# Selective scan: GpSimd multiplies four of sixteen states by their C row, with a third buffer for h

## The chip, the cores and the metric

The kernel runs on one core of one Trainium2 chip. Its time is the device time of one execution in microseconds (us); below, "the time" is the median of three such runs. Inside the core five engines work side by side, each with its own queue of instructions in a fixed order: TensorE (PE in the profile), VectorE (DVE), ScalarE (ACT), GpSimd (POOL) and SyncE (SP). They wait for each other through semaphores. An instruction that waits holds up everything behind it in its own queue, and nothing in the others.

## The reference, cut to what matters

The program is a two-layer decoder on 16 sequences of 128 tokens with 256 channels, in float32. The change touches one of its six stages, a selective state space scan with 16 states per channel:

```
Bm = einsum('bld,dn->bln', x, WB);  Cm = einsum('bld,dn->bln', x, WC)
delta = softplus(dt + dt_proj_bias);  A = -exp(A_log)
for each token t:
    h[b, d, n] = h * exp(delta_t[b, d] * A[d, n]) + delta_t * x_t[b, d] * B_t[b, n]
    y_t[b, d]  = sum over n of h[b, d, n] * C_t[b, n]
out = relu(y @ out_proj.T + out_proj_bias) + D * x
```

## The kernel before, in words

All of it is in `stage_s6`, in the block that follows line 1309. Channels lie on the 128 partitions, in two halves (CH = 2); the free axis holds four sequences of 128 tokens, so one tile is 128 x 1024. The 16 sequences make four groups (g), and each group passes through the 16 states (n, counted from 0). A unit k = 16 g + n is one state of one group; there are 64 units, and every engine runs through them in its own loop.

What a unit does, with the line of each step:

- TensorE spreads B's row of state n over the 128 partitions into the PSUM tile `b_bank` (`spread_b`, L1333), three units ahead, and C's row into `c_bank` (`spread_c`, L1340), one unit ahead. Each of these two tiles exists once.
- ScalarE makes the decay, exp(delta A), in PSUM (L1400, two instructions, two buffers by k), then copies the B row of unit k + 2 to SBUF (`keep_b`, L1391, eight buffers).
- GpSimd multiplies delta x by the copied B row (L1420) into `u`, which has four buffers.
- VectorE scans: h = h decay + u along the tokens (L1448), `h` with two buffers; then it multiplies h by `c_bank` (L1455) into `hc`, with two buffers.
- TensorE adds `hc` into the PSUM tile `y_bank` by four matmuls with the identity (`sum_states`, L1349).

The order in each queue is written out by hand. TensorE, at unit k: `spread_b(k + 3)`, `spread_c(k + 1)`, `sum_states(k)`. ScalarE, at unit k: the decay of k (which waits for the scan of k - 2, because of the two decay buffers), then `keep_b(k + 2)`. VectorE, at unit k: scan of k, product of k. The `spread_b` of a unit waits until the row before it has left `b_bank`; `spread_c(k + 1)` waits until VectorE has done its product k.

Some units carry more. At the second state of a group ScalarE copies the finished y of the group before out of `y_bank` (`keep_y`, L1381), and TensorE's first sum of the new group waits for it. At states 4 and 6 TensorE projects that y (`project`, L1356, four matmuls) into `b_bank`: it first waits until the B row that stands there has been copied, and ScalarE, one unit later, empties the bank with `relu` (L1386). After state 9 VectorE closes the group before with two instructions on two SBUF inputs (`finish`, L1437). The last group's projection, relu and finish stand behind the loop.

The lines of ScalarE on which much below rests:

```
last.then_inc(decayed, 1)
if k + AHEAD - 1 < UNITS:
    keep_b(k + AHEAD - 1)
```

They say that the decay of the next unit stands behind the copy of a B row, in one queue.

Of the kernel before, what the change touches and what calls it, by code (L numbers as in the profile page):

```python
# [14 lines left out]
ALU = mybir.AluOpType  # L15
# [4 lines left out]
P = 128  # L20
# [1118 lines left out]
def stage_s6(nc, x_proj, dt_proj, dt_bias, A_log, D_skip, out_proj, out_bias, XT, YT, ident, before):  # L1139
# [10 lines left out]
    with ExitStack() as ctx:  # L1150
# [159 lines left out]
        UNITS = NG * STATES  # L1310
        AHEAD = 3
        O_STEP, FINISH = (4, 6), 9
        u, b_rows = s.sb("u", [P, RING, CH, GT]), s.sb("b_rows", [P, 2 * RING, GT])
        h, hc = (s.sb(n, [P, 2, CH, GT]) for n in ("h", "hc"))
        y, r = s.sb("y", [P, CH, GT]), s.sb("r", [P, CH, GT])
        (b_made, c_made, b_kept, decayed, cleared, u_made, scanned, weighed, y_made, y_kept, o_made, o_kept, added) = (
            s.sem(n) for n in ("b_made", "c_made", "b_kept", "decayed", "cleared", "u_made", "scanned", "weighed",
# [1 line left out]
        decay = [s.ps(f"decay{k}", [P, CH, GT]) for k in range(2)]  # L1319
        b_bank, c_bank = s.ps("b_bank", [P, GT]), s.ps("c_bank", [P, GT])  # L1320
        y_bank = s.ps("y_bank", [P, CH, GT])

        with nc.Block() as block:

            @block.tensor
            def _(pe):
                def spread_b(k):

                    g, n = k // STATES, k % STATES
                    wait(pe, b_kept, k)  # L1330
                    if n > O_STEP[0] + AHEAD:
                        wait(pe, o_kept, CH * (g - 1) + (2 if n > O_STEP[1] + AHEAD else 1))
                    nc.tensor.matmul(b_bank[:, :], eye[:, n:n + 1].to_broadcast([2 * BC, P]),  # L1333
                                     parts[:, g * GT:(g + 1) * GT], start=True, stop=True).then_inc(b_made, 1)

                def spread_c(k):

                    g, n = k // STATES, k % STATES
                    wait(pe, weighed, k)
                    nc.tensor.matmul(c_bank[:, :], eye[:, STATES + n:STATES + n + 1].to_broadcast([2 * BC, P]),  # L1340
                                     parts[:, g * GT:(g + 1) * GT], start=True, stop=True).then_inc(c_made, 1)

                def sum_states(k):
                    g, n = k // STATES, k % STATES
                    if n == 0:
                        wait(pe, y_kept, g)
                    pe.wait_ge(weighed, k + 1)
                    for c in range(CH):
                        last = nc.tensor.matmul(y_bank[:, c, :], ident[:, :], hc[:, n % 2, c, :],  # L1349
                                                start=n == 0, stop=n == STATES - 1)  # L1350
                    last.then_inc(y_made, 1)

                def project(g, e, bank):
                    pe.wait_ge(y_kept, g + 1)
                    for c in range(CH):
                        last = nc.tensor.matmul(bank[:, :], WOT[:, c, e * P:(e + 1) * P], y[:, c, :],  # L1356
                                                start=c == 0, stop=c == CH - 1)
                    last.then_inc(o_made, 1)

                for k in range(AHEAD):  # L1360
                    spread_b(k)
                spread_c(0)
                for k in range(UNITS):
                    g, n = k // STATES, k % STATES
                    if k + AHEAD < UNITS:
                        spread_b(k + AHEAD)
                    if g and n in O_STEP:
                        pe.wait_ge(b_kept, k + AHEAD + 1)
                        project(g - 1, O_STEP.index(n), b_bank)
                    if k + 1 < UNITS:  # L1370
                        spread_c(k + 1)
                    sum_states(k)
                project(NG - 1, 0, b_bank)
                project(NG - 1, 1, c_bank)

            @block.scalar
            def _(act):
                def keep_y(g):
                    wait(act, o_made, CH * g)
                    act.wait_ge(y_made, (g + 1) * STATES)  # L1380
                    nc.scalar.activation(y[:, :, :], y_bank[:, :, :], ACT.Copy).then_inc(y_kept, 1)  # L1381

                def relu(g, e, bank):
                    wait(act, added, g)
                    act.wait_ge(o_made, CH * g + e + 1)
                    nc.scalar.activation(r[:, e, :], bank[:, :], ACT.Relu, bias=ob[:, e:e + 1]).then_inc(o_kept, 1)  # L1386

                def keep_b(k):
                    act.wait_ge(b_made, k + 1)
                    wait(act, u_made, k - 2 * RING + 1)  # L1390
                    nc.scalar.activation(b_rows[:, k % (2 * RING), :], b_bank[:, :], ACT.Copy).then_inc(b_kept, 1)  # L1391

                for k in range(AHEAD - 1):
                    keep_b(k)
                act.wait_ge(cleared, 2)
                for k in range(UNITS):
                    g, n = k // STATES, k % STATES
                    wait(act, scanned, k - 1)
                    for c in range(CH):
                        last = nc.scalar.activation(  # L1400
                            decay[k % 2][:, c, :].rearrange("p (b t) -> p b t", b=GB)[:, :, 1:T],
                            delta[:, c, GB * g:GB * g + GB, 1:T], ACT.Exp, scale=A[:, c, n:n + 1])
                    last.then_inc(decayed, 1)
                    if k + AHEAD - 1 < UNITS:
                        keep_b(k + AHEAD - 1)
                    if g and n - 1 in O_STEP:
                        relu(g - 1, O_STEP.index(n - 1), b_bank)
                    if g and n == 1:
                        keep_y(g - 1)
                keep_y(NG - 1)  # L1410
                relu(NG - 1, 0, b_bank)
                relu(NG - 1, 1, c_bank)

            @block.gpsimd
            def _(pool):
                for k in range(UNITS):
                    g, n = k // STATES, k % STATES
                    wait(pool, scanned, k - RING + 1)
                    pool.wait_ge(b_kept, k + 1)
                    nc.gpsimd.tensor_tensor(  # L1420
                        u[:, n % RING, :, :].rearrange("p c (b t) -> p c b t", b=GB),
                        dx[:, :, GB * g:GB * g + GB, :],
                        b_rows[:, k % (2 * RING), :].rearrange("p (b t) -> p b t", b=GB).unsqueeze(1)
                        .to_broadcast([P, CH, GB, T]), ALU.mult).then_inc(u_made, 1)

            @block.vector
            def _(dve):
                for k in range(2):
                    nc.vector.memset(decay[k][:, :, :].rearrange("p c (b t) -> p (c b) t", b=GB)[:, :, 0:1],
                                     0.0).then_inc(cleared, 1)  # L1430

                def finish(g):

                    dve.wait_ge(o_kept, CH * (g + 1))
                    here = slice(g * GB, g * GB + GB)
                    for c in range(CH):
                        last = nc.vector.scalar_tensor_tensor(  # L1437
                            YT[:, c, here, :], XT[:, c, here, :], skip[:, c:c + 1],
                            r[:, c, :].rearrange("p (b t) -> p b t", b=GB), ALU.mult, ALU.add)
                    last.then_inc(added, 1)  # L1440

                for k in range(UNITS):
                    g, n = k // STATES, k % STATES
                    dve.wait_ge(cleared, 2)
                    dve.wait_ge(decayed, k + 1)
                    dve.wait_ge(u_made, k + 1)
                    wait(dve, weighed, k - 1)
                    nc.vector.tensor_tensor_scan(  # L1448
                        h[:, n % 2, :, :].rearrange("p c t -> p (c t)"),
                        decay[k % 2][:, :, :].rearrange("p c t -> p (c t)"),  # L1450
                        u[:, n % RING, :, :].rearrange("p c t -> p (c t)"), 0.0, ALU.mult, ALU.add).then_inc(scanned, 1)
                    dve.wait_ge(scanned, k + 1)
                    dve.wait_ge(c_made, k + 1)
                    wait(dve, y_made, k - 1)
                    nc.vector.tensor_tensor(hc[:, n % 2, :, :], h[:, n % 2, :, :],  # L1455
                                            c_bank[:, :].unsqueeze(1).to_broadcast([P, CH, GT]),
                                            ALU.mult).then_inc(weighed, 1)
                    if g and n == FINISH:
                        finish(g - 1)
                finish(NG - 1)  # L1460
# [566 lines left out]
```

## Time and profile before

| what | value |
| --- | --- |
| median of three runs | 1882.17 us (1880.72 to 1896.48) |
| the profiled execution's own time | 1899.59 us |
| its span, first to last instruction | 1897.8 us |
| scan loop in it, first scan to last product | 964.28 to 1203.33 us |
| mean granted TensorE clock over the span | 0.87 of full speed |
| busy over the whole span | PE 74%, DVE 60%, POOL 40%, ACT 38% |

The shares of the whole span mix six stages with different limits, so they say little about this one. For the scan loop the profile is read in stretches of it, then by groups of instructions and waits, then instruction by instruction.

### The profile page before, as it was taken

The page shows a single profiled execution, that of the slowest core. Times are in us where ns is not written, and L with a number is a line of the kernel's source. Part 1 is how long each engine was busy: PE and PEld are TensorE (multiplying, and loading weights), DVE is VectorE, ACT ScalarE, POOL GpSimd, SP SyncE. Part 2 cuts the span into 40 slices and gives each one's busy share as a digit, 9 for nine tenths or more (in the row PEclk, how much of TensorE's full clock was granted, in tenths as well). Part 3 has the DMA queues.
Part 4 walks back from the last instruction along what each step waited for, and adds up shares of the span by engine and source line. Part 5 has one row for each costly group of instructions (what it writes and reads, how often), then busy time and mean ns, then how long its engine had stood idle before and what let it go on. Part 6 is the DMA issues. An engine that isn't in the chain of part 4 may idle for free. (4 is left out here: it accounts for less than half of the span.)

```text
span 1897.8 us, 21149 instructions
## 1 busy us (share of the span) xinstructions
PE 1410.0 (74%) x6771; PEld 1040.6 (55%) x6772; DVE 1143.3 (60%) x1542; ACT 714.3 (38%) x1541; POOL 750.0 (40%) x621
## 2 busy tenths in 40 slices
PE   4999999999971002304768888693269999999997
PEld 3888888888861001103323232373247777777776
DVE  4444444444448987889479999769943333333333
ACT  3344444444433224764455545232033232323221
POOL 2333233323103643182166666567323333334321
PEclk8999999999985555757789999786569999999999
DMA  6221102100000011000000000100110101010001
GB/s 190 55 45 45 37 10 44 44 0 0 0 1 0 0 39 42 0 0 0 13 0 0 1 1 0 45 1 0 46 45 1 46 1 46 1 46 1 0 1 45
DMA packets 38225, 42.31 MB, mean 22 GB/s; under 512 B 4881, under 2 KB 34497, under 8 KB 38017
## 3 DMA queue, kind: packets, MB, share of 16 engines
q1 hardware_dynamic: 38144, 41.30, 7.8%
q8 instruction: 43, 0.70, 0.2%
q14 instruction: 38, 0.30, 0.1%
HBM read 39.19 MB, written 2.10 MB: 22 GB/s over the span
## 5 line engine op out<-in xcount | busy, mean ns | idle before, releaser
L1886 POOL TENSOR_TENSOR moe_hidden_rest<-moe_hidden,moe_hidden_head 128x512 fp32r<-128x512 f32 x100 | 128.3, 1283 | 305.7 <-ACT moe_hidden_head L1857 305.7
L1925 DVE TENSOR_TENSOR moe_scaled<-moe_silu,moe_value_bank 128x512 f32<-128x512 f32 x100 | 68.8, 688 | 291.4 <-PE moe_value_bank L1812 291.4
L360 POOL TENSOR_TENSOR attn_probs<-attn_probs,attn_inverse_sums 128x512 f32<-128x512 f32 x64 | 66.7, 1042 | 352.0 <-DVE attn_inverse_sums L514 352.0
L1420 POOL TENSOR_TENSOR s_u<-s_dx,s_b_rows 128x1024 f32<-128x1024 f32 x64 | 151.5, 2370 | 88.7 <-ACT s_b_rows L1391 88.7
L1864 ACT ACTIVATE moe_silu<-moe_gate_bank 128x512 f32<-128x512 f32 x100 | 59.8, 598 | 335.8 <-PE moe_gate_bank L1812 335.8
L1448 DVE TENSOR_TENSOR_SCAN s_h<-s_decay,s_u 128x1024 f32<-128x1024 f32 x64 | 146.1, 2283 | 8.0 <-ACT s_decay L1400 8.0
L1349 PE MATMUL s_y_bank<-s_hc,all_ident 128*128 128x512 f32 x256 | 135.8, 655 | 2.5 <-ACT s_y L1381 1.5
L558 ACT ACTIVATE attn_probs<-attn_s_bank,attn_neg_max 128x128 f32<-128x128 f32 x256 | 90.6, 366 | 66.9 <-DVE attn_neg_max L507 66.9
L531 ACT ACTIVATE attn_probs_turned<-attn_t_bank 128x512 f32<-128x512 f32 x64 | 38.2, 597 | 165.5 <-PE attn_t_bank L398 165.5
L842 PE MATMUL ffn_back<-all_ident,all_y 128*128 128x128 f32 x32 | 7.3, 423 | 123.3 <-PEq L69 123.3
L500 DVE TENSOR_SCALAR attn_keys<-attn_k_bank,attn_bk 128x512 f32<-128x512 f32 x64 | 48.0, 751 | 72.3 <-PE attn_k_bank L379 72.3
L1810 PE MATMUL moe_y_bank<-moe_hidden_head,moe_weight_head 128*128 128x512 f32 x200 | 88.4, 442 | 0.9 <-POOL moe_hidden_rest L1886 0.9
L1400 ACT ACTIVATE s_decay<-s_delta,s_a 128x508 f32<-128x508 f32 x128 | 82.4, 680 | 6.6 <-DVE s_h L1448 6.6
L507 DVE TENSOR_REDUCE attn_neg_max<-attn_s_bank 128x4 f32<-128x512 f32 x64 | 44.3, 692 | 65.6 <-PE attn_s_bank L444 64.0
L1455 DVE TENSOR_TENSOR s_hc<-s_h,s_c_bank 128x1024 f32<-128x1024 f32 x64 | 78.1, 1221 | 6.3 <-DVE s_h L1448 3.5
L421 PE MATMUL attn_v_bank<-attn_weight_head,attn_xh 128*128 128x256 f32 x256 | 78.1, 305 | 5.1 <-PEq L69 5.1
L1053 PE MATMUL ffn_turn_bank<-all_identb,ffn_q 128*128 128x128 bf16 x128 | 10.9, 233 | 93.7 <-DVE ffn_q L1000 93.7
L1810 PE MATMUL moe_gate_bank<-moe_xh,moe_weight_head 128*128 128x512 f32 x200 | 79.1, 395 | 1.9 <-PEq L1669 1.8
L1563 POOL TENSOR_TENSOR conv_weighed<-conv_kv,conv_xt 128x128 f32<-128x128 f32 (+3 forms) x80 | 68.6, 901 | 25.2 <-DVE all_y L1587 14.7
L1812 PE MATMUL moe_gate_bank<-moe_xl,moe_weight_head 128*128 128x512 f32 x200 | 78.3, 392 | 0.0
L1811 PE MATMUL moe_gate_bank<-moe_xh,moe_weight_rest 128*128 128x512 f32 x200 | 78.3, 392 | 0.0
L1810 PE MATMUL moe_value_bank<-moe_xh,moe_weight_head 128*128 128x512 f32 x200 | 78.1, 390 | 0.0
(317 smaller groups left out, 4255.1 us busy)
## 6 DMA issues: line engine op xcount, KB each, us to landing
moe_raw<-in_moe_gate SPq DMA_DIRECT2D x5, 640.0 KB, 5.2
moe_raw<-in_moe_value SPq DMA_DIRECT2D x5, 640.0 KB, 6.6
moe_raw<-in_moe_down SPq DMA_DIRECT2D x5, 640.0 KB, 8.0
all_x<-in_x SPq DMA_DIRECT2D x4, 512.0 KB, 5.6
all_y<-in_ctx SPq DMA_DIRECT2D x1, 2048.0 KB, 12.5
attn_codes<-in_L_attn_wq_codes SPq DMA_DIRECT2D x8, 256.0 KB, 2.6
attn_scales<-in_L_attn_wq_scales SPq DMA_DIRECT2D x32, 64.0 KB, 3.4
attn_codes<-in_L_attn_wk_codes SPq DMA_DIRECT2D x8, 256.0 KB, 3.7
```

The costliest lines, as they stand in the source:

```text
L421: nc.tensor.matmul(v_bank[:, k * PW:(k + 1) * PW], XH[:, c, b, :], WH[:, w, 4 + c, :], start=c == 0, stop=False)
L558: last = nc.scalar.activation(PR[:, j, b, :], s_bank[:, b * T:(b + 1) * T], ACT.Exp, bias=NM[:, j, b:b + 1], accum_out=SM[:, j, b:b + 1])
L1349: last = nc.tensor.matmul(y_bank[:, c, :], ident[:, :], hc[:, n % 2, c, :], start=n == 0, stop=n == STATES - 1)
L1400: last = nc.scalar.activation(decay[k % 2][:, c, :].rearrange("p (b t) -> p b t", b=GB)[:, :, 1:T], delta[:, c, GB * g:GB * g + GB, 1:T], ...
L1420: nc.gpsimd.tensor_tensor(u[:, n % RING, :, :].rearrange("p c (b t) -> p c b t", b=GB), dx[:, :, GB * g:GB * g + GB, :], b_rows[:, k % (2 ...
L1448: nc.vector.tensor_tensor_scan(h[:, n % 2, :, :].rearrange("p c t -> p (c t)"), decay[k % 2][:, :, :].rearrange("p c t -> p (c t)"), u[:, ...
L1455: nc.vector.tensor_tensor(hc[:, n % 2, :, :], h[:, n % 2, :, :], c_bank[:, :].unsqueeze(1).to_broadcast([P, CH, GT]), ALU.mult).then_inc(w ...
L1810: nc.tensor.matmul(out, a_head, b_head, start=first, stop=False)
L1811: nc.tensor.matmul(out, a_rest, b_head, start=False, stop=False)
L1812: return nc.tensor.matmul(out, a_head, b_rest, start=False, stop=last)
L1886: nc.gpsimd.tensor_tensor(HL[:, r, :], hidden[:, r, :], HH[:, r, :].bitcast(F32), ALU.subtract).then_inc(hl_made, 1)
L1925: nc.vector.tensor_tensor(scaled[:, r, :], silu[:, r, :], value_bank[r][:, :], ALU.mult).then_inc(scaled_made, 1)
```

## The change

States 2, 5, 10 and 13 of every group are taken from VectorE: GpSimd makes their product with the C row. GpSimd reads it from SBUF, so ScalarE first copies the row out of `c_bank` into `c_row` (one buffer), at unit k + 1 behind the decay and the B row's copy; `spread_c` of the next unit waits for that copy in place of VectorE's product. GpSimd takes its product of unit k - 3 behind its `u` of unit k, and writes `hc_pool` (one buffer). TensorE sums such a state one unit later, behind that unit's own sum. `h` has three buffers in place of two, and a scan waits for the product of the unit three before it.

```diff
--- before.py
+++ after.py
@@ -1310,8 +1310,11 @@
         UNITS = NG * STATES
         AHEAD = 3
         O_STEP, FINISH = (4, 6), 9
+        POOLED = (2, 5, 10, 13)
         u, b_rows = s.sb("u", [P, RING, CH, GT]), s.sb("b_rows", [P, 2 * RING, GT])
-        h, hc = (s.sb(n, [P, 2, CH, GT]) for n in ("h", "hc"))
+        h, hc = s.sb("h", [P, 3, CH, GT]), s.sb("hc", [P, 2, CH, GT])
+        hc_pool, c_row = s.sb("hc_pool", [P, CH, GT]), s.sb("c_row", [P, GT])
+        c_kept, pooled = s.sem("c_kept"), s.sem("pooled")
         y, r = s.sb("y", [P, CH, GT]), s.sb("r", [P, CH, GT])
         (b_made, c_made, b_kept, decayed, cleared, u_made, scanned, weighed, y_made, y_kept, o_made, o_kept, added) = (
             s.sem(n) for n in ("b_made", "c_made", "b_kept", "decayed", "cleared", "u_made", "scanned", "weighed",
@@ -1320,6 +1323,25 @@
         b_bank, c_bank = s.ps("b_bank", [P, GT]), s.ps("c_bank", [P, GT])
         y_bank = s.ps("y_bank", [P, CH, GT])
 
+        def on_pool(k):
+            return k % STATES in POOLED
+
+        def on_pool_before(k):
+
+            return k // STATES * len(POOLED) + sum(n < k % STATES for n in POOLED)
+
+        def product_done(eng, k):
+
+            if k >= 0 and on_pool(k):
+                eng.wait_ge(pooled, on_pool_before(k) + 1)
+            elif k >= 0:
+                eng.wait_ge(weighed, k - on_pool_before(k) + 1)
+
+        def sums_before(k):
+
+            n, late = k % STATES, on_pool(k - 1)
+            return k + (1 if on_pool(k) else -1 if late else 0)
+
         with nc.Block() as block:
 
             @block.tensor
@@ -1336,7 +1358,10 @@
                 def spread_c(k):
 
                     g, n = k // STATES, k % STATES
-                    wait(pe, weighed, k)
+                    if k and on_pool(k - 1):
+                        pe.wait_ge(c_kept, on_pool_before(k))
+                    else:
+                        product_done(pe, k - 1)
                     nc.tensor.matmul(c_bank[:, :], eye[:, STATES + n:STATES + n + 1].to_broadcast([2 * BC, P]),
                                      parts[:, g * GT:(g + 1) * GT], start=True, stop=True).then_inc(c_made, 1)
 
@@ -1344,9 +1369,10 @@
                     g, n = k // STATES, k % STATES
                     if n == 0:
                         wait(pe, y_kept, g)
-                    pe.wait_ge(weighed, k + 1)
+                    product_done(pe, k)
                     for c in range(CH):
-                        last = nc.tensor.matmul(y_bank[:, c, :], ident[:, :], hc[:, n % 2, c, :],
+                        source = hc_pool[:, c, :] if on_pool(k) else hc[:, n % 2, c, :]
+                        last = nc.tensor.matmul(y_bank[:, c, :], ident[:, :], source,
                                                 start=n == 0, stop=n == STATES - 1)
                     last.then_inc(y_made, 1)
 
@@ -1369,7 +1395,10 @@
                         project(g - 1, O_STEP.index(n), b_bank)
                     if k + 1 < UNITS:
                         spread_c(k + 1)
-                    sum_states(k)
+                    if not on_pool(k):
+                        sum_states(k)
+                    if k and on_pool(k - 1):
+                        sum_states(k - 1)
                 project(NG - 1, 0, b_bank)
                 project(NG - 1, 1, c_bank)
 
@@ -1403,6 +1432,10 @@
                     last.then_inc(decayed, 1)
                     if k + AHEAD - 1 < UNITS:
                         keep_b(k + AHEAD - 1)
+                    if k and on_pool(k - 1):
+                        act.wait_ge(c_made, k)
+                        wait(act, pooled, on_pool_before(k - 1))
+                        nc.scalar.activation(c_row[:, :], c_bank[:, :], ACT.Copy).then_inc(c_kept, 1)
                     if g and n - 1 in O_STEP:
                         relu(g - 1, O_STEP.index(n - 1), b_bank)
                     if g and n == 1:
@@ -1413,7 +1446,7 @@
 
             @block.gpsimd
             def _(pool):
-                for k in range(UNITS):
+                def product(k):
                     g, n = k // STATES, k % STATES
                     wait(pool, scanned, k - RING + 1)
                     pool.wait_ge(b_kept, k + 1)
@@ -1423,6 +1456,22 @@
                         b_rows[:, k % (2 * RING), :].rearrange("p (b t) -> p b t", b=GB).unsqueeze(1)
                         .to_broadcast([P, CH, GB, T]), ALU.mult).then_inc(u_made, 1)
 
+                for k in range(UNITS + RING - 1):
+                    if k < UNITS:
+                        product(k)
+                    if k >= RING - 1 and on_pool(k - RING + 1):
+                        i = k - RING + 1
+                        pool.wait_ge(scanned, i + 1)
+                        pool.wait_ge(c_kept, on_pool_before(i) + 1)
+                        if on_pool_before(i):
+                            before_ = i - 1
+                            while not on_pool(before_):
+                                before_ -= 1
+                            pool.wait_ge(y_made, sums_before(before_) + 1)
+                        nc.gpsimd.tensor_tensor(hc_pool[:, :, :], h[:, i % 3, :, :],
+                                                c_row[:, :].unsqueeze(1).to_broadcast([P, CH, GT]),
+                                                ALU.mult).then_inc(pooled, 1)
+
             @block.vector
             def _(dve):
                 for k in range(2):
@@ -1444,17 +1493,19 @@
                     dve.wait_ge(cleared, 2)
                     dve.wait_ge(decayed, k + 1)
                     dve.wait_ge(u_made, k + 1)
-                    wait(dve, weighed, k - 1)
+                    product_done(dve, k - 3)
                     nc.vector.tensor_tensor_scan(
-                        h[:, n % 2, :, :].rearrange("p c t -> p (c t)"),
+                        h[:, k % 3, :, :].rearrange("p c t -> p (c t)"),
                         decay[k % 2][:, :, :].rearrange("p c t -> p (c t)"),
                         u[:, n % RING, :, :].rearrange("p c t -> p (c t)"), 0.0, ALU.mult, ALU.add).then_inc(scanned, 1)
-                    dve.wait_ge(scanned, k + 1)
-                    dve.wait_ge(c_made, k + 1)
-                    wait(dve, y_made, k - 1)
-                    nc.vector.tensor_tensor(hc[:, n % 2, :, :], h[:, n % 2, :, :],
-                                            c_bank[:, :].unsqueeze(1).to_broadcast([P, CH, GT]),
-                                            ALU.mult).then_inc(weighed, 1)
+                    if not on_pool(k):
+                        dve.wait_ge(scanned, k + 1)
+                        dve.wait_ge(c_made, k + 1)
+                        if k >= 2:
+                            dve.wait_ge(y_made, sums_before(k - 2 if not on_pool(k - 2) else k - 4) + 1)
+                        nc.vector.tensor_tensor(hc[:, n % 2, :, :], h[:, k % 3, :, :],
+                                                c_bank[:, :].unsqueeze(1).to_broadcast([P, CH, GT]),
+                                                ALU.mult).then_inc(weighed, 1)
                     if g and n == FINISH:
                         finish(g - 1)
                 finish(NG - 1)
```

## Rows read from the trace of the kernel before

**Rows 1.** Loop stretch, us; busy PE, PEld, DVE, ACT, POOL; PEclk; DMA share, GB/s

```profile
1010.00:1020.00 10.00, 8.14 (x18) 2.90 (x17) 9.89 (x7) 4.98 (x9) 6.70 (x4) 1.00 0.00 0
...
1180.00:1190.00 10.00, 5.95 (x9) 2.14 (x8) 9.93 (x6) 1.97 (x4) 2.95 (x2) 0.68 0.00 0
```

**Rows 2.** Groups of instructions in the scan loop: busy us, mean ns, idle before, its releaser

```profile
L1420 POOL TENSOR_TENSOR s_u<-s_dx,s_b_rows 128x1024 f32<-128x1024 f32 x64 | 151.5, 2370 | 88.7 <-ACT s_b_rows L1391 88.7
L1448 DVE TENSOR_TENSOR_SCAN s_h<-s_decay,s_u 128x1024 f32<-128x1024 f32 x64 | 146.1, 2283 | 8.0 <-ACT s_decay L1400 8.0
L1349 PE MATMUL s_y_bank<-s_hc,all_ident 128*128 128x512 f32 x256 | 135.8, 655 | 2.5 <-ACT s_y L1381 1.5 <-DVE s_hc L1455 1.0
...
L1455 DVE TENSOR_TENSOR s_hc<-s_h,s_c_bank 128x1024 f32<-128x1024 f32 x64 | 78.1, 1221 | 6.3 <-DVE s_h L1448 3.5 <-PE s_c_bank L1340 0.7
```

**Rows 3.** Waits in the scan loop: us in total, times, longest

```profile
ACT s_b_rows L1391 <- PE s_b_bank L1333: 100.9, 62, 5.2
POOL s_u L1420 <- ACT s_b_rows L1391: 88.7, 61, 6.9
```

**Rows 4.** Timeline, second group, one ordinary state: start, us, engine, instruction, idle before

```profile
1033.40 2.28 DVE L1448 TENSOR_TENSOR_SCAN s_h<-s_decay,s_u 128x1024 f32<-128x1024 f32 x1
1033.46 1.29 ACT L1400 ACTIVATE s_decay<-s_delta,s_a 128x508 f32<-128x508 f32 x2
...
1033.54 0.49 PE L1340 MATMUL s_c_bank<-s_bc_parts,s_eye 64*128 64x512 f32 x1 [0.61 <-DVE s_hc L1455]
...
1033.96 1.98 PE L1349 MATMUL s_y_bank<-s_hc,all_ident 128*128 128x512 f32 x4
...
1035.72 1.22 DVE L1455 TENSOR_TENSOR s_hc<-s_h,s_c_bank 128x1024 f32<-128x1024 f32 x1
...
1035.88 0.49 PE L1333 MATMUL s_b_bank<-s_bc_parts,s_eye 64*128 64x512 f32 x1
...
1036.86 2.28 DVE L1448 TENSOR_TENSOR_SCAN s_h<-s_decay,s_u 128x1024 f32<-128x1024 f32 x1
```

**Rows 5.** Timeline, second group, the first projection step

```profile
1036.40 0.60 ACT L1391 ACTIVATE s_b_rows<-s_b_bank 128x512 f32<-128x512 f32 x1 [1.66 <-PE s_b_bank L1333]
...
1037.05 1.98 PE L1356 MATMUL s_b_bank<-s_y,s_out_proj_turned 128*128 128x512 f32 x4 [0.69 <-ACT s_b_rows L1391]
...
1039.66 1.29 ACT L1400 ACTIVATE s_decay<-s_delta,s_a 128x508 f32<-128x508 f32 x2
...
1041.04 2.29 DVE L1448 TENSOR_TENSOR_SCAN s_h<-s_decay,s_u 128x1024 f32<-128x1024 f32 x1 [0.25 <-ACT s_decay L1400]
```

**Rows 6.** Groups of GpSimd's instructions of this size elsewhere, shapes kept apart

```profile
L667 POOL TENSOR_TENSOR wkv_e_new<-wkv_y_old,wkv_den 128x1024 f32<-128x1024 f32 x4 | 16.3, 4065 | 12.4 <-DVE wkv_den L728 12.4
...
L647 POOL TENSOR_TENSOR wkv_e_new<-wkv_xt,wkv_peak 128x1024 f32<-128x1024 f32 x4 | 8.0, 1997 | 56.3 <-DVE wkv_peak L706 56.3
```

**Rows 7.** Timeline, second group, the copy of y at its begin

```profile
1023.09 1.02 ACT L1381 ACTIVATE s_y<-s_y_bank 128x1024 f32<-128x1024 f32 x1
...
1024.16 1.98 PE L1349 MATMUL s_y_bank<-s_hc,all_ident 128*128 128x512 f32 x4 [0.49 <-ACT s_y L1381]
```

**Rows 8.** Timeline, last group, from the two closing VectorE instructions on

```profile
1177.65 3.51 DVE L1437 SCALAR_TENSOR_TENSOR all_y<-s_xt,s_skip,s_r 128x512 f32<-128x512 f32 x2
...
1177.94 2.67 POOL L1420 TENSOR_TENSOR s_u<-s_dx,s_b_rows 128x1024 f32<-128x1024 f32 x1 [0.80 <-ACT s_b_rows L1391]
...
1184.67 0.79 PE L1340 MATMUL s_c_bank<-s_bc_parts,s_eye 64*128 64x512 f32 x1 [4.05 <-DVE s_hc L1455]
...
1185.39 3.78 PE L1349 MATMUL s_y_bank<-s_hc,all_ident 128*128 128x512 f32 x4
```

**Rows 9.** Timeline, behind the loop, the same two closing instructions

```profile
1211.06 1.41 DVE L1437 SCALAR_TENSOR_TENSOR all_y<-s_xt,s_skip,s_r 128x512 f32<-128x512 f32 x2 [7.73 <-ACT s_r L1386]
```

**Rows 10.** Timeline, first group, the decay and the scan of state 3

```profile
973.20 1.29 ACT L1400 ACTIVATE s_decay<-s_delta,s_a 128x508 f32<-128x508 f32 x2
...
974.66 2.28 DVE L1448 TENSOR_TENSOR_SCAN s_h<-s_decay,s_u 128x1024 f32<-128x1024 f32 x1
```

## The prediction

> **What bounds the kernel now.** I read the scan loop alone, in ten-microsecond stretches first. In an ordinary one VectorE is busy for 9.89 of 10 us, TensorE for 8.14, GpSimd for 6.70, ScalarE for 4.98 [rows 1]. So VectorE sets the pace, but TensorE has less than a fifth of its time left. By groups of instructions, the scan costs VectorE 2283 ns and the product 1221 ns per unit, and both hardly idle [rows 2]. The waits say where the other queues stand: ScalarE waited 100.9 us for B rows from TensorE, GpSimd 88.7 us for their copies [rows 3]. These waits cost nothing as long as the row arrives in time; the reader should see in them the chain that is next. The timeline of one state shows how much time that chain has. A unit takes 3.46 us, scan to scan; TensorE's queue runs C row, sum, B row at 1033.54, 1033.96 and 1035.88, so a sum holds it for 1.92 us; the decay that the scan at 1036.86 needs is ready at 1034.75 [rows 4]. This **cover** of 2.11 us is what the change lives on, since that decay stands in ScalarE's queue behind the copy of a B row, and the B row stands in TensorE's queue behind a sum.
>
> **What VectorE saves.** Sixteen products go. Without one, the next scan starts 2.20 to 2.32 us after the scan before it (its 2.28 us, less the 0.08 by which product and scan overlap, or plus the 0.04 ahead of a product) instead of 3.46 [rows 4]: 1.14 to 1.26 us each. I take 1.25, since no wait on the scan itself is left between them. Were all else covered: 16 x 1.25 = 20.0 us.
>
> **What the moved steps cost**, for a pooled state i, counted from its scan's start.
> - The copy of the C row. The B row of i+3 is spread at 2.48; its copy starts 0.52 later and the next instruction of ScalarE 0.49 after that, as a copy and an exponential stand elsewhere [rows 4, 5]. A copy takes 0.60, TensorE starts 0.05 behind one [rows 5], and a C row is usable some 0.59 after it starts. Sum: 4.73, where VectorE could take the product of i+1 at 2.20 + 2.32 = 4.52. Loss 0.2 each.
> - GpSimd's product. No row shows it. Rows of 128x1024 on GpSimd run from 1997 to 4065 ns [rows 6]; I take 2.37, the row of u, which is nearest (two SBUF inputs, one broadcast, same stage) [rows 2]. GpSimd starts u of i+3 at 3.73, the product at 6.1, and ends at 8.5. TensorE finishes the sum of i+1 at 5.94 + 0.06 + 0.42 + 1.92 = 8.34, so the late sum waits about 0.2 to 0.3. GpSimd's total, 20 x 2.37 = 47 us in a group of some 60, does not bind; h's third buffer is free at 8.5, long before the scan of i+3.
> - The late sum. It is the expensive part: the sum of i now stands behind that of i+1 and ahead of B row i+5, which comes 1.92 us later, and through ScalarE's queue the decay of i+4. States 2 and 5, and 10 and 13, are three apart: then the scan of i+4 also comes 1.25 earlier, as i+3 has no product. The cover is overdrawn: 1.92 + 1.25 - 2.11 = 1.06, plus 0.1 for the hand-over. VectorE waits 1.15 there, 1.4 where GpSimd is late too. With five states between pooled ones 2.11 - 1.92 is just enough.
>
> **The pair 10 and 13** saves 2.5, less 0.2 for the C row (ahead of state 11 the copy has time), 1.15 and 0.1: gain 1.1.
>
> **The pair 2 and 5** meets the projections. The chain from the B row at 1035.88 over its copy, the projection, relu and decay to the scan of state 6 at 1041.04 is 5.16 us long and already ends last [rows 4, 5]. It begins 1.92 later behind the sum of state 2, and another 0.2 by two delays that I follow through the queues: the copy of y at a group's begin, for which TensorE waits 0.49 now [rows 7], holds the chain by 1.0 more, most of which VectorE's wait at state 3 (0.9) hides. So the scan of state 6 comes 2.15 later than now, and the 2.5 saved are waited away ahead of it. Behind it, the second projection has state 5's sum behind it: C row of 6 (0.2), C row of 7 (0.2), decay of 8 (0.35), C row of 8 (0.8), decay of 9 (0.3) are late, 1.85 against the 1.05 there now. Loss of the pair: 2.15 + 0.8 = 2.95.
>
> **The clock behind state 9.** Two closing instructions hold VectorE for 3.51 us; TensorE then idles for 4.05, its granted clock falls (0.68 in that stretch, between the levels of 1.2 and 2.4 GHz), and its next sum takes 3.78 instead of 1.98 [rows 1, 4, 8]. The same gap remains (4.1 by my count), but two sums stand behind it, those of 11 and 10, with no cover left. The first costs 1.8 more and its C row 0.3; the second was slow too in one of the three groups, 0.6 on average. Against this stands what such stretches cost VectorE now, part of the idle 8.0 and 6.3 us of the loop [rows 2]; I take 0.5 a group. Net 2.2.
>
> **Sum.** Groups 2 to 4: 3 x (2.95 - 1.1 + 2.2) = +12.2. The first group has no projection and no closing: its start is cold, with 0.17 of cover at state 3 (decay ready at 974.49, scan at 974.66) [rows 10], so its first pair loses 0.4 and its second gains 0.6. At the end state 15's sum stands behind state 13's: +1.0. Together +13. From the profiled execution's 1899.6 that makes 1912.6; that execution stood 17.4 above the median, so against the median it is 1895.
>
> Two rules bear on this. The Trainium skill, "GPSIMD Engine Reference" (Engine selection), advises against GpSimd for elementwise work, as about twice as slow with two inputs; the rows of u and hc agree (2370 against 1221), and if the slower product stood in series it would cost 16 x 1.15 = 18 us. The same page of the Trainium skill (Key points) says GpSimd contends with VectorE instructions with two SBUF inputs: the closing pair takes 3.51 beside GpSimd and 1.41 alone [rows 8, 9], while scans and products, with one input in PSUM, don't vary beside u.
>
> **The rivals.**
> - *The queues as above, but the clock holds* behind state 9, as TensorE still does a C row and a B row in the gap: 1895 - 6.6 = 1888. For it: a spread of TensorE's work. Against: the gap left is as long as that of 4.05.
> - *VectorE keeps what it saves*: the B rows arrive in time after all, because the cover is larger than one state shows. Up to 20 us: 1862, and 1870 with half of it. For it: VectorE's share of 9.89 [rows 1]. Against: every part of the arithmetic that overdraws the cover is a row. It cannot go beyond 1862.
> - *GpSimd's product is dear.* Place: `hc_pool`, behind u in GpSimd's queue. Price: from 2.2 us on it ends after TensorE is ready for it, and each further tenth is handed on by the late sum in all 16 cases. At 3.2 us 16 x 0.85 = 13.6 more, 1909; at 4.07, 1922. For it: the same size takes 4065 ns in another stage [rows 6]. Against: it does what u does, with the same neighbours.
>
> **How the numbers follow.** Chances: the forecast 0.55, the holding clock 0.17, VectorE's saving 0.12, dear products 0.16. One per cent, 19 us, is about what a measurement of this kernel can tell from no change, as its three runs lie 16 us apart. Below 1863.3 lies only the whole saving: 0.04. Above 1901 lie most of the dear products and the upper part of the forecast, whose terms are each uncertain by some 2 us a group: 0.22. Within: 0.74. The range takes in the holding clock, half of VectorE's saving at the low end, and a product of 3.2 us at the high end: 1874 to 1908. If GpSimd's instructions fell clear of the closing pair, that pair would give back up to 2.1 a group, 6 us, which lies inside.
>
> **What would show it.** Right: the scan's idle total grows from 8 to some 30 us, released by the decay; scans of states 6 and 14 (behind a pooled state) wait longest, 1 to 5 us; TensorE shows eight matmuls of sums in a row at states 3, 6, 11, 14; behind state 9 sums of 3.8 us. Wrong: scans that follow each other without waits; GpSimd's product far from 2.4 us; TensorE's clock at 1.00 behind state 9; or scans that wait for `pooled`.

## The result and the profile after

The changed kernel is slower: 1919.49 us in the median of four runs (1914.17 to 1921.13) against 1887.38 us for the kernel before beside it (1880.72 to 1896.48), ratio of the means 1.0162 with a 95% interval of 1.0107 to 1.0217. The forecast was 1895 us, slower by 0.7%, with a range of 1874 to 1908. The sign was right, the size was not.

The profiled execution took 1914.17 us, its span 1912.4 us. The whole programs of two executions differ by several us in stages that the change doesn't touch, so the scan loop is read by itself, from its first scan to its last product on VectorE: 239.05 us before, 264.67 us after, 25.6 more. What stands behind the loop until the closing pair ends grew from 9.15 to 12.34 us. Together 28.8 us: nearly the whole difference of the medians, 32.1 us.

In stretches of ten microseconds (the columns are those of [rows 1]):

```profile
990.00:1000.00 10.00, 7.63 (x18) 2.88 (x18) 9.79 (x6) 5.63 (x10) 8.87 (x5) 1.00 0.01 2
...
1010.00:1020.00 10.00, 9.96 (x16) 3.67 (x15) 5.96 (x4) 2.43 (x6) 6.24 (x3) 0.69 0.00 0
1020.00:1030.00 10.00, 7.35 (x10) 3.10 (x11) 8.43 (x5) 3.97 (x7) 7.49 (x4) 0.66 0.00 1
```

Between pooled states VectorE still sets the pace. Behind states 10 and 13 of the first group it works for 5.96 of 10 us, TensorE for 9.96, and TensorE's granted clock is 0.69: part of the stretch is at 1.2 GHz. This group has no closing pair ahead of it, and before the change its clock stood at 1.00 here [rows 1]. By groups of instructions and by waits over the loop (answering [rows 2, 3]):

```profile
L1453 POOL TENSOR_TENSOR s_u<-s_dx,s_b_rows 128x1024 f32<-128x1024 f32 x64 | 151.1, 2363 | 80.7 <-ACT s_b_rows L1420 77.9 <-DVE s_h L1497 2.8
L1497 DVE TENSOR_TENSOR_SCAN s_h<-s_decay,s_u 128x1024 f32<-128x1024 f32 x64 | 145.8, 2284 | 41.8 <-ACT s_decay L1429 31.3 <-issue 10.5
L1375 PE MATMUL s_y_bank<-s_hc,all_ident 128*128 128x512 f32 x192 | 114.7, 728 | 4.1 <-ACT s_y L1410 4.1
...
L1506 DVE TENSOR_TENSOR s_hc<-s_h,s_c_bank 128x1024 f32<-128x1024 f32 x48 | 58.6, 1221 | 16.3 <-PE s_c_bank L1365 8.8 <-issue 5.4
...
L1471 POOL TENSOR_TENSOR s_hc_pool<-s_h,s_c_row 128x1024 f32<-128x1024 f32 x16 | 37.5, 2346 | 0.0
```

```profile
ACT s_b_rows L1420 <- PE s_b_bank L1355: 115.5, 47, 7.4
...
PEld s_y_bank L1375 <- POOL s_hc_pool L1471: 2.6, 3, 0.9
```

VectorE lost 78.1 - 58.6 = 19.5 us of work, as the change meant, and gained 33.8 us of idle time ahead of scans and 10.0 ahead of products. GpSimd's product takes 2346 ns, as its u does, and TensorE waited for it for 2.6 us in all. ScalarE's longest wait for a B row grew from 5.2 to 7.4 us. A sum's matmul takes 728 ns in the mean instead of 655: the clock. One pair of pooled states (10 and 13 of the first group) in order of time:

```profile
1003.67 4.46 DVE L1497 TENSOR_TENSOR_SCAN s_h<-s_decay,s_u 128x1024 f32<-128x1024 f32 x2
...
1006.15 0.50 PE L1355 MATMUL s_b_bank<-s_bc_parts,s_eye 64*128 64x512 f32 x1
...
1007.82 0.50 PE L1365 MATMUL s_c_bank<-s_bc_parts,s_eye 64*128 64x512 f32 x1 [1.18 <-ACT s_c_row L1438]
...
1008.16 0.39 PE L1355 MATMUL s_b_bank<-s_bc_parts,s_eye 64*128 64x512 f32 x1
...
1009.69 0.79 PE L1365 MATMUL s_c_bank<-s_bc_parts,s_eye 64*128 64x512 f32 x1 [1.14 <-DVE s_hc L1506]
...
1010.41 3.78 PE L1375 MATMUL s_y_bank<-s_hc,all_ident 128*128 128x512 f32 x4
...
1013.98 2.99 PE L1375 MATMUL s_y_bank<-s_hc_pool,all_ident 128*128 128x512 f32 x4
...
1016.90 0.49 PE L1355 MATMUL s_b_bank<-s_bc_parts,s_eye 64*128 64x512 f32 x1
...
1017.92 1.29 ACT L1429 ACTIVATE s_decay<-s_delta,s_a 128x508 f32<-128x508 f32 x2
...
1019.29 2.29 DVE L1497 TENSOR_TENSOR_SCAN s_h<-s_decay,s_u 128x1024 f32<-128x1024 f32 x1 [4.01 <-ACT s_decay L1429]
```

Two scans run back to back in 4.46 us, so a product saved is worth what was said. But TensorE, with no sum to do, idles 1.18 us until the C row has been copied and 1.14 us ahead of the next C row, with 0.73 us of work between. Then its clock is down: the C row takes 0.79, the two sums 3.78 and 2.99 us instead of 1.98 each, the B row behind them comes at 1016.90, and VectorE waits 4.01 us for the decay.

### The profile page after: what moved, and what is told of

It reads as the page before. It is cut to its first block and busy times, and to the rows that moved or that the text cites. A ratio compares the mean times of both kernels' runs of the same rounds, so it can differ in the third digit from the quotient of the medians.

```text
span 1912.4 us, 21180 instructions
## 1 busy us (share of the span) xinstructions
PE 1420.7 (74%) x6772; PEld 1047.1 (55%) x6772; DVE 1109.7 (58%) x1526; ACT 720.7 (38%) x1557; POOL 791.1 (41%) x637
## 5 line engine op out<-in xcount | busy, mean ns | idle before, releaser
L1497 DVE TENSOR_TENSOR_SCAN s_h<-s_decay,s_u 128x1024 f32<-128x1024 f32 x64 | 145.8, 2284 | 41.8 <-ACT s_decay L1429 31.3
L1375 PE MATMUL s_y_bank<-s_hc,all_ident 128*128 128x512 f32 x192 | 114.7, 728 | 4.1 <-ACT s_y L1410 4.1
L421 PE MATMUL attn_v_bank<-attn_weight_head,attn_xh 128*128 128x256 f32 x256 | 78.1, 305 | 5.0 <-PEq L69 5.0
L1420 ACT ACTIVATE s_b_rows<-s_b_bank 128x512 f32<-128x512 f32 x64 | 38.1, 595 | 115.5 <-PE s_b_bank L1355 115.5
L1862 PE MATMUL moe_y_bank<-moe_hidden_head,moe_weight_rest 128*128 128x512 f32 x200 | 77.8, 389 | 0.0
```

The costliest lines, as they stand in the source:

```text
L421: nc.tensor.matmul(v_bank[:, k * PW:(k + 1) * PW], XH[:, c, b, :], WH[:, w, 4 + c, :], start=c == 0, stop=False)
L1375: last = nc.tensor.matmul(y_bank[:, c, :], ident[:, :], source, start=n == 0, stop=n == STATES - 1)
L1497: nc.vector.tensor_tensor_scan(h[:, k % 3, :, :].rearrange("p c t -> p (c t)"), decay[k % 2][:, :, :].rearrange("p c t -> p (c t)"), u[:, ...
L1862: nc.tensor.matmul(out, a_rest, b_head, start=False, stop=False)
```

## The experiments

Theories: (1) the clock, which falls at pooled states because TensorE idles there; (2) the order of TensorE's queue, two sums ahead of a B row, whatever the clock; (3) the late C row. The table has all runs; "loop" as above, "slow sums" are sums of over 2.2 us that begin in the loop, the first one at its cold start among them. These and the closing pair are read from one profiled execution of each kernel. The ratio is that of the means, to the kernel before as it ran beside each (medians of 1881.96 to 1887.38).

| kernel | loop, us | slow sums | closing pair, us | median, us | ratio and interval |
| --- | --- | --- | --- | --- | --- |
| before | 239.05 | 5 | 3.5 | | |
| changed | 264.67 | 16 | 3.6 to 3.7 | 1919.49 | 1.0162 (1.0107 to 1.0217) |
| e1_fill | 251.34 | 6 | 3.7 | 1895.37 | 1.0048 (1.0014 to 1.0081) |
| e2_sum_moved | 247.08 | 13 | 1.41 | 1895.8 | 1.0062 (1.0032 to 1.0093) |
| e3_crow_first | 265.26 | 20 | 3.7 | 1913.11 | 1.0148 (1.0097 to 1.0199) |
| e4_all | 233.06 | 6 | 1.41 | 1878.84 | 0.9977 (0.9946 to 1.0009) |
| e5_placed | 243.33 | 7 | 4.07 | 1891.1 | 1.0029 (1.0003 to 1.0054) |
| e6_placed_bare | 257.20 | 13 | 4.05 | 1912.65 | 1.0137 (1.0082 to 1.0192) |
| e7_before_fill | 237.15 | 1 | 3.5 | 1884.57 | one run |
| e8_one_state | 247.49 | 10 | 3.5 | 1886.06 | 1.0015 (0.9987 to 1.0044) |
| e9_all_but_6 | 229.95 | 6 | 1.41 | 1882.05 | 0.9990 (0.9947 to 1.0032) |
| e10_sum_2_at_7 | 256.89 | 10 | 3.5 | 1907.52 | 1.0119 (1.0078 to 1.0161) |
| e11_fill_more | 242.07 | 1 | 3.7 | 1887.88 | 1.0020 (0.9973 to 1.0067) |

**TensorE kept at work (e1_fill, e11_fill_more).** In the changed kernel:

```diff
+                    if on_pool(k):
+                        idle_work(1)
+                    if k and on_pool(k - 1):
+                        idle_work(1)          # e11_fill_more: 4 at state 11 of groups 2 to 4
                     if k + 1 < UNITS:
                         spread_c(k + 1)
```

`idle_work` is a matmul of the identity with zeros, added into `y_bank`.

> The changed kernel, with two extra matmuls on zeros (added into y_bank, so the result is the same) in the two gaps that TensorE has at every pooled state: ahead of the C row that waits for ScalarE's copy (gap 1.18 us) and ahead of the next C row (gap 1.14 us). A full-speed matmul of this size holds TensorE for 0.96 us, so neither gap is overrun. Theory 1 (the clock): TensorE's granted clock falls at the pooled states because it idles twice there, and the slow sums are what VectorE then waits for. Then the sums behind a pooled state take 1.98 instead of up to 3.78 us, the scan loop shrinks from 264.7 us (first scan to last product) to 246 to 252, and the time by 12 to 19 us, to 1900 to 1907. Theory 2 (the queue's order alone): two sums in a row ahead of the B row cost it all, whatever the clock; then the loop stays at 262 to 268 us and the time at 1917 to 1923.

> e1_fill with three more matmuls on zeros in the gap behind state 9 (3.4 us left of it in e1_fill), groups 2 to 4. It holds the clock at every place, so the loop shows what the queue's order alone costs in the changed kernel: by the prediction's sum without its clock term, 239.05 + 3 x (2.95 - 1.1) - 0.2 = 244.4, and at most 247 with the extra matmuls; e1_fill had 251.3 with two slow stretches left. If the loop stays above 249 with all sums at 1.98 us, the order costs more than the prediction said.

e1_fill took 13.3 us off the loop and left slow sums, besides the first, behind state 9 alone, in three groups; the time fell further than was expected, to 1895. e11_fill_more closed that gap as well, and no sum but the first is slow. The same pair of states as above, in its timeline:

```profile
1001.69 4.46 DVE L1508 TENSOR_TENSOR_SCAN s_h<-s_decay,s_u 128x1024 f32<-128x1024 f32 x2
...
1004.58 1.13 PE L1389 MATMUL s_y_bank<-s_zeros,all_ident 128*128 128x512 f32 x2
...
1006.48 1.12 PE L1389 MATMUL s_y_bank<-s_zeros,all_ident 128*128 128x512 f32 x2
...
1008.11 1.98 PE L1376 MATMUL s_y_bank<-s_hc,all_ident 128*128 128x512 f32 x4
...
1010.16 1.98 PE L1376 MATMUL s_y_bank<-s_hc_pool,all_ident 128*128 128x512 f32 x4
...
1014.47 2.29 DVE L1508 TENSOR_TENSOR_SCAN s_h<-s_decay,s_u 128x1024 f32<-128x1024 f32 x1 [1.17 <-ACT s_decay L1439]
```

With more work on TensorE, not less, both sums take 1.98 us and VectorE's wait falls from 4.01 to 1.17. So the clock cost the changed kernel's loop 264.67 - 242.07 = 22.6 us: 4.4 in the first group, and 6.6, 4.9 and 6.7 in the others. The kernel before lost some to it too: its loop is 237.15 with the clock held (e7_before_fill, below), 1.9 less. Of the 25.6 us by which the loop grew, 22.6 - 1.9 = 20.7 are therefore the clock, and 242.07 - 237.15 = 4.9 the order, together with whatever the extra matmuls themselves cost. Theory 1 holds for the size. The Trainium skill, "TensorE: Matmul & The Clock Gate" (Part 1), says that the low clock is the engine's default state and that activity releases it; these runs agree, as matmuls on zeros were enough.

**The order (e2_sum_moved, e4_all, e9_all_but_6, e10_sum_2_at_7).**

```diff
+        LATE = {2: 3, 5: 3, 10: 3, 13: 2}
...
                         spread_b(k + AHEAD)
+                    for d in (3, 2):
+                        if k >= d and on_pool(k - d) and LATE[(k - d) % STATES] == d:
+                            sum_states(k - d)
...
                         sum_states(k)
-                    if k and on_pool(k - 1):
-                        sum_states(k - 1)
```

> The changed kernel with the sum of a pooled state moved further back in TensorE's queue: behind the next B row, two units later for state 13 and three for 2, 5 and 10 (for 2 and 10 this is the gap in which TensorE waits for the copy of the C row). Theory 2 (order): the B rows are on time again, so VectorE's waits for the decay behind a pooled state (4 to 5 us at states 6, 2.5 to 4 at states 14) go, the loop falls to 225 to 240 us and the time to 1880 to 1895. Theory 1 (clock alone): one sum stands between the gaps instead of two, but the clock still falls; the sums still take 3.7 us at the pooled states and the loop stays above 250 us, the time above 1900.

The loop lost 17.6 us and twelve sums besides the first stayed slow, so each theory alone missed. Not all of the 17.6 is the order: the closing pair takes 1.41 us here and 3.6 to 3.7 in the changed kernel, in each of three groups, up to 6.8 us that neither theory counted. At states 14 VectorE's wait for the decay fell from between 2.8 and 4.0 us to between 0.8 and 1.5: with one sum between a gap and the B row, the cover bears most of a slow clock there. At state 6 it did not: the wait is 6.15 us in the last two groups, against 3.99 and 5.32 in the changed kernel. The losses by clock and by order are not to be added. The clock cost 22.6 us where two sums stand in a row, and 13.9 where one sum stands between the gaps (e6_placed_bare against e5_placed, below, though six sums besides the first are slow in e5_placed itself).

e4_all has this, the swap of e3_crow_first and `idle_work(1)` at the unit behind each pooled one; the two below change it further:

```diff
-                    if k and on_pool(k - 1):
+                    if k and on_pool(k - 1) and n != 6:      # e9_all_but_6, e10_sum_2_at_7
                         idle_work(1)
...
-        LATE = {2: 3, 5: 3, 10: 3, 13: 2}
+        LATE = {2: 5, 5: 3, 10: 3, 13: 2}                   # e10_sum_2_at_7
```

> All three edits together, with one matmul on zeros per pooled state (ahead of the second gap only): the sum moved back, the C row's copy first, TensorE kept at work. Theory 1 and 2 together: neither the order nor the clock holds VectorE, so it keeps most of the 20 us that the sixteen products were worth: loop 222 to 232 us, time 1865 to 1878, at least 0.3% faster than before the change. If the loop stays above 240 us, something else than these two binds.

233.06 us, 1878.84 us: each just above what was expected, the loop 6 us under that of the kernel before. The time's interval still takes in 1. The clock was not held everywhere: behind state 9 it fell in groups 3 and 4 (five slow sums). These groups took 61.1 and 60.8 us, from one group's first scan to the next one's or to the loop's end, where group 2, without a slow sum, took 57.4.

> e4_all with one edit: the matmul on zeros at state 6 is left out, where it stood between the second projection and the C row of state 7 (VectorE waited 0.76 us for that row). Order theory: three groups gain 0.6 to 0.9 us each, loop 230 to 232 us (e4_all 233.1), time 0.3 to 0.5% below that of the kernel before the change. Rival: the clock falls at state 6 without that matmul, the sums there take 3 to 3.8 us, loop 233 to 240.

229.95 us, just under what order said, and partly by luck. The wait of 0.76 us for the C row of state 7 is gone in all three groups, as order said. But against e4_all the first two groups grew by 1.5 and 4.6 us and the last two shrank by 4.5 and 4.7, as the slow sums now stand in the first two groups and stood in the last two there. By the loop the kernel is 9.1 us ahead of the kernel before, some 6 of them by its closing pair; by the time, 0.9990, that is not shown.

> e9_all_but_6 with the sum of state 2 at state 7 in place of state 5, out of the projections' way: C row of state 6 no longer stands behind it (VectorE waited 0.91 us), but sums of states 2 and 5 now stand in two units that follow each other. If the projections' chain gains more than the crowd costs: loop 227 to 230 us, time 0.5 to 0.6% below that of the kernel before. If the crowd costs more: loop 231 to 236.

Both were missed: 256.89. Its waits over the loop name what neither theory had:

```profile
POOL s_hc_pool L1484 <- PE s_y_bank L1380: 27.9, 5, 6.3
DVE s_h L1511 <- POOL s_hc_pool L1484: 21.9, 4, 5.6
```

`hc_pool` exists once. With the sum of state 2 at state 7, GpSimd can't begin the product of state 5 before, and the third buffer of `h` is held until it has: the scan of state 8 waits.

**The C row (e3_crow_first).**

```diff
-                    if k + AHEAD - 1 < UNITS:
-                        keep_b(k + AHEAD - 1)
                     if k and on_pool(k - 1):
                         act.wait_ge(c_made, k)
                         wait(act, pooled, on_pool_before(k - 1))
                         nc.scalar.activation(c_row[:, :], c_bank[:, :], ACT.Copy).then_inc(c_kept, 1)
+                    if k + AHEAD - 1 < UNITS:
+                        keep_b(k + AHEAD - 1)
```

> The changed kernel with one swap in ScalarE's queue: the copy of the C row stands ahead of the copy of the B row, not behind it. C rows behind a pooled state come about 1.1 us earlier and the gap of 1.18 us in TensorE goes, but TensorE then idles longer ahead of the following C row. Theory 1 (clock): the idle time is only moved, so some of the slow sums stay; loop 255 to 264 us, time 1909 to 1919. Theory 3 (the late C row itself is what costs): the whole loss goes with it, loop under 245 us, time under 1900.

The loop is 265.26, a little above what theory 1 expected; theory 3 falls. The idle time was moved to the next C row (1.61 us ahead of it behind state 10 of the first group, in place of 1.14), and 19 sums besides the first were slow.

**Other places (e5_placed, e6_placed_bare, e8_one_state).** e5 is e4 with `POOLED = (2, 7, 10, 13)` and `LATE = {2: 5, 7: 3, 10: 3, 13: 2}`; e6 is e5 without `idle_work`; e8 is the changed kernel with `POOLED = (12,)`.

> e4_all with state 5's part given to state 7: GpSimd takes states 2, 7, 10 and 13, and the sum of state 2 stands five units later, at state 7, so that no late sum and no late copy lies between the two projections. In e4_all VectorE still waits some 4 us per group at states 6 and 7 and 8, behind the projections. Theory (order and clock together, the projections' chain being what is left): these waits fall to the 1 to 2 us that the kernel before the change has there too, the loop shrinks from 233.1 to 223 to 229 us and the time to 1868 to 1875, 0.4 to 0.8% faster than before the change. Rival (the projections' chain has no cover in any order): loop 231 to 236, time 1876 to 1882.

> e5_placed without the matmuls on zeros. Clock theory: the granted clock falls again behind pooled states (sums of 3 to 3.8 us), but with one sum between the gaps most of it is covered: loop 5 to 14 us longer than that of e5_placed. If the clock had been a side effect of the order alone, the sums stay at 1.98 and the loop is the same within 2 us.

e5 missed, 243.33: the wait of 2 us behind a projection moved from state 6 to state 8, the closing pair met GpSimd again (4.07 us, where e4 had 1.41), and behind it the clock fell. e6 is 13.9 us longer than e5, at the upper end for the clock.

> The changed kernel with one state per group on GpSimd, state 12, far from the projections and from any other pooled state. Order theory: 2.11 us of cover take the second sum (1.92), so the product saved (1.25 less 0.2 to 0.3) is kept: loop 235 to 236 us, time 3 to 4 us below that of the kernel before. Clock theory: the clock falls at this one state as well, the two sums take 5 to 7.5 us instead of 3.9, the decay comes 1 to 3.5 us late, and the loop is 239 to 249 us.

Both are seen in one run. State 12 of the first group and of the second:

```profile
1013.14 1.98 PE L1375 MATMUL s_y_bank<-s_hc,all_ident 128*128 128x512 f32 x4
...
1015.19 1.98 PE L1375 MATMUL s_y_bank<-s_hc_pool,all_ident 128*128 128x512 f32 x4
...
1019.51 2.29 DVE L1497 TENSOR_TENSOR_SCAN s_h<-s_decay,s_u 128x1024 f32<-128x1024 f32 x1
```

```profile
1068.48 3.78 PE L1375 MATMUL s_y_bank<-s_hc,all_ident 128*128 128x512 f32 x4
...
1073.91 0.49 PE L1365 MATMUL s_c_bank<-s_bc_parts,s_eye 64*128 64x512 f32 x1 [1.17 <-ACT s_c_row L1438]
...
1076.49 3.29 PE L1375 MATMUL s_y_bank<-s_hc,all_ident 128*128 128x512 f32 x4
```

In the first group the clock held through the same two gaps (1.17 and 1.14 us), the cover took the second sum, and the scan four units on, the last line, waited for nothing, as the prediction's arithmetic has it; the group is 0.9 us shorter than in the kernel before. In the other groups the clock was already down behind state 9 (the first line of the second fence is state 11's sum) and fell again at 12. The changed kernel has such places too: behind state 5 of its first group, gaps of 1.18 and 1.15 us left both sums at 1.98. So the gaps don't bring the clock down every time; why they did in one place and not in another stays open.

**The control (e7_before_fill).** In the kernel before:

```diff
+                    if g and n == FINISH + 1:
+                        for _ in range(3):
+                            nc.tensor.matmul(y_bank[:, 0, :], ident[:, :], zeros[:, :], start=False, stop=False)
                     if k + 1 < UNITS:
                         spread_c(k + 1)
```

> The kernel before the change with three matmuls on zeros in the gap of 4.05 us that TensorE has behind state 9 of groups 2 to 4. Clock theory: the sums behind it take 1.98 in place of 3.78 us, and since they are covered by 2.11 us there, the loop shrinks by only 0.3 to 1.5 us (239.05 before). If it shrinks by more than 3 us, the clock costs the kernel before the change more than its waits show; if it grows, the extra matmuls have a price of their own.

1.9 us less, slightly more than expected: that is all the clock cost the kernel before, which has cover for a single slow sum. 1.4 of it are in the last group, the one in which two sums that follow each other were slow.

## Why the prediction was wrong

- *What VectorE saves*: right. Two scans in 4.46 us, and the queue's idle time is what ate it.
- *What the moved steps cost*: right in kind and size. GpSimd's product took 2346 ns against the 2370 taken. The late C row cost 0.28. In e11_fill_more, with the clock held, the scan of state 14 waited 0.85 to 1.17 us against 1.15, that of state 6 in groups 2 to 4 waited 4.0, where the prediction had the 2.5 saved and 2.15 more go by, less what is lost ahead of it. With the clock held before and after, the order came to 4.9 us in the loop; the prediction's terms without the clock make 5.4 there.
- *The clock behind state 9*: the step that failed, a term mis-sized. It put the fall at one place, because the one gap before the change was 4.05 us long [rows 8], and priced it at 2.2 a group, 6.6 in all, above what it cost before; in the first group it put it at nothing. Its queue arithmetic leaves TensorE the gaps of 1.2 us at the pooled states, but it didn't ask what they do to the clock. The clock cost 22.6 us in the loop, 20.7 more than in the kernel before. Sums were slow behind 11 of the 16 pooled states, in every group; the first group alone lost 4.4 us by it.
- *At the end* 1.0 was forecast and 3.2 came, by the same cause: two slow sums stand there (3.78 and 2.62 us). With the clock held (e11_fill_more) that stretch grew by 0.4 alone, from 9.15 to 9.55.
- *The rivals*: the holding clock was set on the wrong side of the forecast; dear products did not occur. A rival in which the clock falls at the pooled states was missing, and it is what happened. Half of VectorE's saving would make 1872 us, not the 1870 given.
- *What would show it*: the eight matmuls in a row and the waits at states 6 and 14 came as said (2.6 to 5.3 us). The scans' idle total rose to 41.8 us, not 30.

## What to carry to other kernels

Work taken out of one queue leaves gaps in the queue that served it. When an engine off the critical path has as little time left as TensorE here (busy for 8.14 of 10 us), look at each new gap of TensorE and count what stands behind it at the low clock, not only at the long idle stretches that the profile before shows. Moving a step back in a queue can win the time back, if one counts what waits for that step: with the same sixteen products on GpSimd, the loop is 264.67 us in the changed kernel and 247.08 in e2_sum_moved (up to 6.8 of these 17.6 us by the closing pair), while in e10_sum_2_at_7 the one buffer of `hc_pool` held VectorE for 21.9 us.

## What the runs showed of the hardware

- TensorE's clock fell at gaps of 1.18 and 1.14 us with 0.73 us of work between them, where gaps of 0.6 us in each unit had left it at 1.00; matmuls on zeros in those gaps held it (sums of 1.98 us in e11_fill_more). It did not fall at every such pair: five of the changed kernel's sixteen pooled states have no slow sum behind them.
- The closing pair of VectorE, with two SBUF inputs each, took 3.5 to 4.07 us in the runs where GpSimd worked beside it and 1.41 in e2_sum_moved, e4_all and e9_all_but_6, whose order happened to keep GpSimd clear of it. Here are the pair and the GpSimd instructions about it in e4_all:

```profile
1052.96 4.69 POOL L1468 TENSOR_TENSOR s_u<-s_dx,s_b_rows 128x1024 f32<-128x1024 f32 x2 [2.16 <-ACT s_b_rows L1435]
...
1058.01 1.41 DVE L1502 SCALAR_TENSOR_TENSOR all_y<-s_xt,s_skip,s_r 128x512 f32<-128x512 f32 x2
...
1059.89 2.36 POOL L1468 TENSOR_TENSOR s_u<-s_dx,s_b_rows 128x1024 f32<-128x1024 f32 x1 [2.25 <-ACT s_b_rows L1435]
```

  That is worth 2.1 us in each of three groups and makes up about as much as e4_all is ahead of the kernel before.
